# GpSimd's elementwise works of 512 and 1024 columns issued in pieces of 256 columns, in a fused decoder layer

## The edit

Each GpSimd operation of 512 or 1024 columns in six works becomes two or four operations on 256 columns each, in the same place of the order. The semaphore is raised by the last piece alone. No other engine's code changes. The compares of the gates, `v_rest`, `v_lo`, `attn`, the norms' small works and the second stage stay as they were.

```diff
                         if name == "x_scale" and n == 3:
-                            pool.tensor_tensor(x_sb[:, :, :], x_sb[:, :, :],
-                                               x_inv[:, :, None].to_broadcast([P, TILES, D]), ALU.mult).then_inc(x_scaled, 1)
+                            for t in range(TILES):
+                                cut = pool.tensor_tensor(x_sb[:, t, :], x_sb[:, t, :], x_inv[:, t:t + 1].to_broadcast([P, D]), ALU.mult)
+                            cut.then_inc(x_scaled, 1)
...
-                            pool.tensor_tensor(P_half[1][:, n, :], prob[:, n, :, :].rearrange("p h t -> p (h t)"), P_half[0][:, n, :],
-                                               ALU.subtract).then_inc(P_lo, 1)
+                            for h in range(0, 8, 2):
+                                cut = pool.tensor_tensor(P_half[1][:, n, h * P:(h + 2) * P], prob[:, n, h:h + 2, :].rearrange("p h t -> p (h t)"),
+                                                         P_half[0][:, n, h * P:(h + 2) * P], ALU.subtract)
+                            cut.then_inc(P_lo, 1)
...
-                            pool.tensor_tensor(parts[:, 2, :, :], qk32[:, :, :], parts[:, 1, :, :], ALU.subtract).then_inc(lo_written, 1)
+                            for b in range(QK_BLOCKS):
+                                cut = pool.tensor_tensor(parts[:, 2, b, :], qk32[:, b, :], parts[:, 1, b, :], ALU.subtract)
+                            cut.then_inc(lo_written, 1)
...
-                            pool.tensor_tensor(x1[:, :, :], x1[:, :, :], attn[:, :, :], ALU.add).then_inc(x1_sum, 1)
+                            for t in range(TILES):
+                                cut = pool.tensor_tensor(x1[:, t, :], x1[:, t, :], attn[:, t, :], ALU.add)
+                            cut.then_inc(x1_sum, 1)
...
-                            some = slice(4 * n, 4 * n + 4)
...
-                            pool.tensor_tensor(gate_of[:, some, :], gate_of[:, some, :],
-                                               ctxT[:, j, None, :].to_broadcast([P, 4, P]), ALU.mult).then_inc(gate_weighed, 1)
+                            for e in range(4 * n, 4 * n + 4, 2):
+                                cut = pool.tensor_tensor(gate_of[:, e:e + 2, :], gate_of[:, e:e + 2, :],
+                                                         ctxT[:, j, None, :].to_broadcast([P, 2, P]), ALU.mult)
+                            cut.then_inc(gate_weighed, 1)
...
-                            pool.tensor_tensor(product[:, :, :], x2[:, j, None, 0:D].to_broadcast([P, E2, D]), router_r[:, :, :],
-                                               ALU.mult).then_inc(logit_products, 1)
+                            for e in range(E2):
+                                cut = pool.tensor_tensor(product[:, e, :], x2[:, j, 0:D], router_r[:, e, :], ALU.mult)
+                            cut.then_inc(logit_products, 1)
```

## The computation

```python
x = layernorm(x + attention(x))                 # 64 sequences of 128 tokens, 256 features, 16 heads, causal
# weighted experts: every expert of 8 on every token, weighed by a gate
h = relu(einsum('edi,bsi->bsed', proj_in, x));  o = einsum('eid,bsed->bsei', proj_out, h)
gate = einsum('bks,bkse->bse', ctx, one_hot(itok, 8))       # 128 gate entries for each token
x = layernorm(x + einsum('bsei,bse->bsi', o, gate))
# routed FFN: the best of 4 experts for each token
e = argmax(x @ W_router);  h = gelu(x @ W1[e] + b1[e])
x = layernorm(x + layer_norm(h @ Wo + bo + x) * gamma + beta)
```

## Where the time went without the edit

| | before |
|---|---|
| median of the timed runs | 2261.54 us |
| profiled execution | 2258.34 us, span 2256.6 us |
| TensorE matmul (PE) busy | 2036.1 us, 90% |
| VectorE (DVE) busy | 1855.3 us, 82% |
| ScalarE (ACT) busy | 1551.5 us, 69% |
| GpSimd (POOL) busy | 1560.1 us, 69%, 1791 instructions |
| from 1000 to 1100 us: PE, DVE, ACT, POOL busy | 98.02, 90.84, 73.03, 76.49 us |
| granted TensorE clock from 1000 to 1100 us | 1.00 |

### One profiled run, no edit

One profiled execution on the slowest core, in us unless ns is written; L12 is line 12 of the kernel. 1 busy time (PEld: TensorE's weight loads), 2 busy tenths in 40 slices (PEclk: granted clock), 3 DMA queues, 4 the chain that ended last, 5 costly groups with the idle time before them and its releaser, 6 DMA issues. The chain is left out here.

```text
span 2256.6 us, 61413 instructions
## 1 busy us (share of the span) xinstructions
PE 2036.1 (90%) x20437; PEld 1809.9 (80%) x20437; DVE 1855.3 (82%) x3615; ACT 1551.5 (69%) x4267; POOL 1560.1 (69%) x1791
## 2 busy tenths in 40 slices
PE   1359999999999999999999999999999949999997
PEld 1248888878888888888888888888888838999996
DVE  3678999898899989889989999998877527888886
ACT  5576677667677766777767777776776327777775
POOL 1467777667677777777777777777777325777777
PEclk9679999999999999999999999999999969999999
DMA  6797897789987767787766778777774133444440
GB/s 181 154 147 150 156 148 124 120 156 179 190 124 126 142 119 129 139 132 135 128 120 124 126 124 121 139 126 124 136 135 81 20 126 132 140 150 154 145 145 21
DMA packets 710910, 297.20 MB, mean 132 GB/s; under 512 B 566094, under 2 KB 685392, under 8 KB 706256
## 3 DMA queue, kind: packets, MB, share of 16 engines
q1 hardware_dynamic: 698928, 269.68, 63.8%
q0 software_dynamic: 6432, 16.92, 2.1%
q10 hardware_dynamic: 5376, 8.39, 1.1%
HBM read 163.36 MB, written 65.20 MB: 101 GB/s over the span
## 5 line engine op out<-in xcount | busy, mean ns | idle before, releaser
L1347 PE MATMUL outp<-weights,hTh 128*128 128x256 f16 x4096 | 742.7, 273 | 24.9 <-DVE acc L1675 17.3
L1328 PE MATMUL hid<-x1Th,weights 128*128 128x256 f16 x4096 | 697.1, 273 | 16.2 <-DVE hTl L1664 14.7
L1347 PE MATMUL outp<-weights,hTl 128*128 128x256 f16 x2048 | 559.8, 273 | 0.0
L1328 PE MATMUL hid<-x1Tl,weights 128*128 128x256 f16 x2048 | 559.6, 273 | 0.0
L1147 ACT ACTIVATE hTh<-hid 128x512 f16<-128x512 f32 x512 | 297.9, 588 | 302.0 <-PE outp L1347 162.7
L1347 PEld LDWEIGHTS outp<-weights,hTh 128*128 128x128 f16 x4096 | 401.3, 98 | 76.9 <-issue 21.4
L1328 PEld LDWEIGHTS hid<-x1Th,weights 128*128 128x128 f16 x4096 | 394.3, 98 | 69.4 <-DVE hTl L1664 21.4
L1128 ACT ACTIVATE prob<-prob,neg_max 128x128 f32<-128x128 f32 x1024 | 395.9, 392 | 64.2 <-DVE row_inv L1626 63.8
L1664 DVE SCALAR_TENSOR_TENSOR hTl<-hid,hTh 128x512 f16<-128x512 f32 x512 | 348.7, 681 | 33.1 <-ACT hTh L1147 32.2
L918 POOL TENSOR_TENSOR weights<-prob,weights 128x1024 f16<-128x1024 f32 x128 | 272.4, 2128 | 115.3 <-ACT weights L1135 109.5
L952 POOL TENSOR_SCALAR gate_of<-tokT 128x128 f32<-128x128 int32 x512 | 274.2, 545 | 26.0 <-issue 5.9
(11 more groups left out here) (191 smaller groups left out, 4218.0 us busy)
## 6 DMA issues: line engine op xcount, KB each, us to landing
qkT<-qk_scratch SPq DMA_DIRECT2D x384, 128.0 KB
weights<-w_pairs SPq DMA_DIRECT2D x35, 1024.0 KB, 4.8
qk_scratch<-parts SPq DMA_DIRECT2D x96, 256.0 KB, 3.4
qkT<-sorted_rows SPq DMA_DIRECT2D x35, 260.0 KB, 4.7
x_sb<-in_x SPq DMA_DIRECT2D x32, 256.0 KB, 3.3
v_scratch<-v_tok SPq DMA_DIRECT2D x64, 128.0 KB
v_h<-v_scratch SPq DMA_DIRECT2D x64, 128.0 KB, 3.0
attn_scratch<-attn_h SPq DMA_DIRECT2D x64, 128.0 KB, 2.0
```

What stands on the lines that cost most here:

```text
L1328: mm = pe.matmul(hid[n % 2][:, c * T:(c + 1) * T], pin(w, k, first), x1T[v][:, k, :], start=(m == 0), stop=(m == len(terms) - 1))
L1347: mm = pe.matmul(outp[n % 2][:, 0:D], hT[w][:, e % 2, c, j * P:(j + 1) * P], second("pout", v, e * C1 + c), start=(m == 0), stop=(m == len ...
```

## Timing with the edit

The edit saved 1.4% of the run time.

| | before | after |
|---|---|---|
| median of the timed runs | 2261.47 us (4 runs) | 2231.30 us (2222.55 to 2234.55, 4 runs) |
| ratio of the times | | 0.9861, 95% interval 0.9833 to 0.9890 |
| profiled execution, span | 2256.6 us | 2230.6 us |
| VectorE busy | 1855.3 us | 1736.0 us |
| GpSimd busy, instructions | 1560.1 us, 1791 | 1694.1 us, 2655 |

The account below looks back on a forecast made before the run. TensorE, 98% busy in the steady steps, was taken as the bound, waiting mostly on VectorE. Getting back 0.7 us a step over 32 steps, 22 us, gave 2239 us, range 2222 to 2260 us.

Parts of the forecast that it names:

- The lock-out: VectorE's first x1_norm instruction waits until GpSimd's P_lo ends; pieces of 0.67 us shrink that wait by up to 1.45 us.
- end 1.1 us sooner: x1_norm on VectorE ends about 1.1 us sooner, directly ahead of TensorE's two waits of 1.0 us together.
- The term that was mis-sized: Time back on TensorE from x1_norm's earlier end, taken as 0.7 us a step, 22 us over 32 steps.
- both waits of TensorE: Per step about 0.6 us for x1_norm before x1_T and 0.4 us for a low half, both behind x1_norm.
- The price of the pieces: Fixed part of 0.18 us per GpSimd instruction; 27 more a step add at most 4.9 us, mostly off the path.
- delayed by about 0.7 us: 0.7 to 0.9 us of added GpSimd time falls between the scatter and x2_root, for which ScalarE waits 1.1 us a step.
- paid for by an earlier scatter: GpSimd's scatter follows VectorE's place steps, moves forward too and pays for x2_root's delay.
- The slower end: x2_root 0.7 us later, VectorE's output late for TensorE each step, lock-out no shorter: 22 us more, 2284 us; slower 0.11.

## Looking back

### Why the prediction was right, and where its sum fell short

The change cut GpSimd's elementwise works of 512 and 1024 columns into pieces of 256. The forecast was 2239 us (2222 to 2260) against 2261.5 before; measured were 2231.3 us, ratio 0.9861 (0.9833 to 0.9890).

**Main cause.** Some VectorE instructions are held until the GpSimd instruction then running ends, and two such places stood directly ahead of TensorE in each step. One is x1_norm, the two VectorE instructions on 256 columns that apply the first norm, beside the GpSimd work that makes a low half of the probabilities (`P_lo`, 1024 columns) right behind the norm's factor, x1_root. The other is `index`, a small instruction of the routing on 8 columns, beside the first `P_lo` of the same tile; the hidden layer's low half, for which TensorE waits, comes right behind it. With those two works alone in pieces of 256 columns (6 more instructions a step) the kernel took 2224.5 us, ratio 0.9830 (0.9813 to 0.9847): the whole gain. With all other pieces and those two whole it took 2258.3 us, ratio 0.9982.

**The lock-out.** The prediction read from an x1_norm instruction of 2.21 us, which ended just behind a P_lo of 2.12 us, that VectorE is held until the GpSimd instruction ends. That was right. `index`, on 8 columns, took 1.72 us and ended 0.02 us behind the P_lo beside it; its mean fell from 1594 to 199 ns. Cut in two pieces of 512 columns instead of four of 256, the P_lo beside x1_norm held each of its two instructions for a piece, 2.40 us in all, and the time did not move (2261.4 us, ratio 0.9995). With that P_lo whole but moved ahead of x1_root, out of x1_norm's way, the pair took 0.74 us. The Trainium skill, "SBUF — State Buffer", section "Who interferes with whom", says that VectorE and GpSimd share one pair of ports, that whoever issues first has it for the whole instruction, and that a VectorE instruction takes part if it runs in a 2-port mode, or if it reads two inputs from SBUF while the GpSimd instruction reads SBUF too. The trace agrees: `index` reads two SBUF tensors and was held, so does `rank_oh`, another small routing instruction, which went from 0.16 to 1.09 us when the moved P_lo met it, and the reduction of 1024 columns from SBUF beside GpSimd work kept its 1.21 us before and after. x1_norm has one SBUF tensor as input, so by that page it would take part because of a 2-port mode. No run here shows that: when nothing held it, one instruction took 0.41 us, as long as the statistics instruction on the same 256 columns (0.41 us), so its duration shows no sign of a faster mode, and what makes it take part stays open.

**x1_norm.** The prediction had its pair of instructions end 1.1 us sooner. The pair fell from 2.53 to 1.46 us, by 1.07 us, the second instruction waiting for a piece of its own as allowed for. With only the P_lo beside it cut in four, the kernel took 2240.1 us, ratio 0.9897 (0.9868 to 0.9927), and the usual step of the pipeline fell from 51.7 to 50.7 us.

**The term that was mis-sized.** The prediction put both waits of TensorE, 0.6 us for x1_norm and 0.4 us for a low half, behind x1_norm, and took 0.7 us a step back, 22 us in all. The wait on the low half has a cause of its own: `index`, 12 us earlier in the step. It came 23 times when x1_norm alone was freed, and 3 times when the other P_lo was cut too, which took another 0.4 us off the step. The usual step of the changed kernel is 50.3 us instead of 51.7, so 1.4 us came back and not 0.7; over the 31 steps between the first and the last x1_norm it was 1.0 us each (1634.3 to 1603.2 us). The sum of 1.0 us of waits was also low as a bound: a wait is counted from the modelled end of the last matmul. Ahead of x1_T, TensorE's turn of x1_norm's result, the last matmul in the trace before starts at 1000.75 us, the spacing is 0.11 us, and x1_T starts at 1001.68, a gap of 0.82 us where the wait shows 0.67.

**The price of the pieces.** The prediction had 0.18 us for each piece, 4.9 us a step at most. Four pieces of P_lo took 2.57 us where the whole took 2.13, so 0.15 us for each more. Over the whole kernel GpSimd was busy for 134.0 us more with 864 instructions more, 0.155 us each, 4.2 us a step for 27 of them.

**x2_root.** This is GpSimd's factor for the second norm, for which ScalarE waits; GpSimd's scatter of rows lies ahead of it. The prediction had it delayed by about 0.7 us and paid for by an earlier scatter. Both halves are seen. With the 21 other instructions more a step alone, ScalarE waited 0.69 us more a step for it. With all 27 it waited 29.6 us in 23 steps, 1.29 us each against 1.10 before, since the scatter came forward: GpSimd's idle time ahead of it, from 500 to 1700 us, fell from 77.1 to 44.5 us. With the two decisive works cut alone the wait even fell, to 15.9 us, so it is the other 21 that bring the delay.

**The slower end.** The prediction's way to 2284 us was an x2_root later by 0.7 us with the hold-up no shorter. The kernel with the two decisive works whole and the 21 other instructions more is nearly that: ScalarE's wait grew by 0.69 us a step, x1_norm's instructions took 1184 ns instead of 1248 and `index` 1512 instead of 1594. It took 2258.3 us, not 2284. So the delay did not lengthen every step. Most usual steps became 0.1 to 0.8 us shorter; behind 600 us only four grew by more than 1 us: two of the long ones (57.2 and 57.4 us instead of 55.0 and 54.8) and the last two (51.8 and 50.0 instead of 49.0 and 47.7).

**What stays open.** The other 21 pieces alone gave 4 us (interval 1.4 to 7.0 us), while the change with all 27 was not faster than the two works alone. Which of them gives and which takes was not tried, nor whether the later x2_root is what makes those four steps longer. The P_lo beside `index` was not cut alone either: its part is the difference between 2240.1 and 2224.5 us. The first x1_norm started at 138.4 us in the trace before and at 142.6 after; it also started at 142.9 us where only the order was swapped, so these 4 us can't be put down to the pieces.

### What to carry to other kernels

Look for VectorE instructions whose duration does not fit their size (here 1.7 us for 8 columns) and lay them beside the GpSimd instruction that runs then: if both end together, the duration is a wait. Cut or move only the GpSimd works that hold an instruction directly ahead of the bounding engine, here 2 of the 13 works a step that were cut, and make the pieces so short that one piece for each VectorE instruction that meets them is still well below the wait on the whole work. Before moving one, look what it will meet in its new place, and before summing waits, trace each to its own instruction.

### What few would expect of the hardware

The prediction allowed for this and a run was made for it. Halving the GpSimd work did not halve the hold-up of a pair of VectorE instructions: the first waited for the first piece and the second for the second (1.23 us, then the rest of 2.40 us), where the whole work of 2.12 us had held only the first. In the trace GpSimd's next instruction got in between two VectorE instructions that stood back to back.
